# A second layer's in-projection computed once, feature-major, with its convolution taps on ScalarE and VectorE

**Profile.** One profiled execution on the slowest core, in us unless ns is written; L12 is line 12 of the kernel. 1 busy time (PEld: TensorE's weight loads), 2 busy tenths in 40 slices (PEclk: granted clock), 3 DMA queues, 4 the chain that ended last, 5 costly groups with the idle time before them and its releaser, 6 DMA issues.

```text
span 916.4 us, 9759 instructions
## 1 busy us (share of the span) xinstructions
PE 777.1 (85%) x3360; PEld 508.9 (56%) x3360; DVE 503.5 (55%) x785; ACT 365.6 (40%) x641; POOL 430.5 (47%) x381
## 2 busy tenths in 40 slices
PE   3998878979887756659979988499997999997998
PEld 1654434435443433447768965388766465654565
DVE  7359979999797968039314447944506101004433
ACT  1524533445344322236644535710224555553331
POOL 1117798779999999504432266000006223246400
PEclk9989998999999979779988976799898999999899
DMA  7000020002001002894452141000000000000001
GB/s 295 1 0 1 0 91 1 1 4 80 16 12 57 15 15 74 146 90 145 144 151 69 45 159 41 0 1 1 1 1 0 1 1 1 1 0 1 17 29 46
DMA packets 31997, 40.17 MB, mean 44 GB/s; under 512 B 19208, under 2 KB 25224, under 8 KB 31376
## 3 DMA queue, kind: packets, MB, share of 16 engines
q1 hardware_dynamic: 29456, 35.35, 14.4%
q0 software_dynamic: 2496, 4.24, 1.4%
HBM read 31.64 MB, written 11.91 MB: 48 GB/s over the span
## 4 chain that ended last, share of the span: by engine, by line
PE 57%; POOL 19%; DVE 14%; issue 6%; ACT 2%; DMA 0%; POOLq 0%; DVEq 0%; ACTq 0%; PEldq 0%
POOL tI L1680 11%; PE state L1304 6%; PE state L1434 5%; PE state L1314 4%; PE ps L1157 4%; PE ps L1355 3%; PE ps L1554 3%; PE state L1532 3%; POOL xs L1667 3%; POOL tI L1685 3%; PE state L1538 3%; PE state L1545 3%; PE state L1226 3%; PE state L1597 2%; PE state L1469 2%
## 5 line engine op out<-in xcount | busy, mean ns | idle before, releaser
L1680 POOL TENSOR_TENSOR tI<-tJ,tDE 128x512 f32<-128x512 f32 x128 | 161.9, 1290 | 44.4 <-ACT tJ L901 44.1
L1226 PE MATMUL state<-tK,fx 128*128 128x512 f32 x256 | 132.0, 640 | 30.4 <-DVE tK L544 28.8
L901 ACT ACTIVATE tJ<-state 128x1024 f32<-128x1024 f32 x64 | 65.3, 1022 | 133.5 <-DVE tK L530 127.2
L1157 PE MATMUL ps<-tC,wt 128*128 128x512 f32 x192 | 100.3, 646 | 1.2 <-ACT tC L871 0.8
L1226 PEld LDWEIGHTS state<-tK,fx 128*128 128x128 f32 x256 | 47.9, 202 | 95.8 <-DVE tK L544 51.8
L530 DVE TENSOR_TENSOR tK<-state,tFG 128x1024 f32<-128x1024 f32 x62 | 75.3, 1214 | 36.9 <-PE state L1226 19.5
L1240 PE MATMUL ps<-fx,tI 128*128 128x128 f32 x384 | 54.6, 298 | 36.6 <-POOL tI L1685 36.6
L1240 PEld LDWEIGHTS ps<-fx,tI 128*128 128x128 f32 x384 | 48.1, 153 | 58.0 <-POOL tI L1685 50.0
L537 DVE TENSOR_REDUCE ps<-tK 128x128 f32<-128x1024 f32 x64 | 78.3, 1224 | 1.1
L544 DVE TENSOR_TENSOR tK<-tFG,ps 128x1024 f32<-128x1024 f32 x64 | 77.7, 1215 | 1.1
L1750 POOL TENSOR_TENSOR tK<-tJ 128x512 f32<-128x512 f32 x28 | 34.6, 1267 | 80.7 <-PE ps L1554 65.8
(11 more groups left out here) (260 smaller groups left out, 1420.6 us busy)
## 6 DMA issues: line engine op xcount, KB each, us to landing
tBH<-experts SPq DMA_DIRECT2D x23, 514.5 KB, 3.6
xs<-blank SPq DMA_DIRECT2D x1, 2990.0 KB, 16.3
tBH<-xs SPq DMA_DIRECT2D x1, 2080.0 KB, 9.4
tA<-x SPq DMA_DIRECT2D x4, 512.0 KB, 6.8
tA<-x SPq DMA_DIRECT2D x1, 2048.0 KB, 7.6
tBH<-y SPq DMA_DIRECT2D x1, 2048.0 KB, 9.0
out<-tA SPq DMA_DIRECT2D x8, 256.0 KB, 2.1
tBH<-last SPq DMA_DIRECT2D x1, 1344.0 KB, 12.5
```

Of the source, the lines that this page charges most:

```text
L901: a.activation(copies[t % 2][:, hf * HALF:(hf + 1) * HALF], state[:, hf * HALF:(hf + 1) * HALF], ACT.Copy).then_inc(s(f"state_copied{hf}"), 1)
L1157: last = t_.matmul(ps[5 + n if g < 2 else 5][:], lhsT=fold0[:, tap * 3 * P + n * P:tap * 3 * P + (n + 1) * P], rhs=tC[:, g * SC + tap * P: ...
L1226: last = t_.matmul(state[:, c:c + SC], lhsT=F["nident"], rhs=outer[:, c:c + SC], start=False, stop=True, skip_group_check=True)
L1680: last = g.tensor_tensor(out, half(copies[t % 2], hf)[:, :, n * HD:(n + 1) * HD, :], q.unsqueeze(2).broadcast_to([P, H // 2, HD, HD]), ALU ...
```

**Starting point.**

| what | value |
|---|---|
| time, median of 3 runs | 912.03 us (910.0 to 916.39) |
| the profiled execution, its own time | 918.32 us |
| its span | 916.4 us |
| TensorE matmul busy | 777.1 us (85%) |
| VectorE busy | 503.5 us (55%) |
| ScalarE busy | 365.6 us (40%) |
| GpSimd busy | 430.5 us (47%) |
| chain that ended last | TensorE 57%, GpSimd 19%, VectorE 14%, issue 6%, ScalarE 2% |

**Reference program.**

```python
def _L1_attn_ref(u, ...):                     # u = xn, in_proj_w: 384 x 128
    z = rmsnorm(u, pre_norm_w) @ in_proj_w.T  # x2 | x1 | v, 128 features each
    zc = z.transpose(0, 2, 1)
    z_pre = conv_general_dilated(zc, short_w, padding=[(K - 1, 0)], feature_group_count=3 * D, ...)  # K = 3, D = 128
    z_pre = z_pre + short_b[None, :, None]
    x2, x1, v = jnp.split(z_pre, 3, axis=1)
    t = jnp.arange(Lc)
    h = jnp.sum(residues[:, :, None] * jnp.exp(log_poles * t[None, None, :]), axis=1)
    xv = x1 * v
    yconv = ...                               # causal convolution of xv with h, by FFT
    y = (yconv + xv * D_skip[None, :, None]) * x2
    y = y.transpose(0, 2, 1) @ out_proj_w.T + u
    ...                                       # rmsnorm and gated MLP
```

**Patch.** Each of x2, x1 and v is projected once per group by one 128 x 512 matmul from the plain weights, feature-major, into two alternating banks. ScalarE writes the newest tap with its bias into an accumulator in SBUF (start_taps); VectorE adds the other two taps straight from PSUM, in four pieces, since a tap reaches back into the group before (conv_taps). GpSimd multiplies x1 by v, TensorE transposes the product and ScalarE copies it to where the product stood before. x1 and v go through this while the following groups are normalised; the gate logits are done in two halves in the same loop; x2 goes through it between the groups of the long convolution. The folded weights and their multiplication, the halo columns and the bias rows go. The wait for the last weights moves to the experts.

```diff
-        znT, fold1 = tDE[:, 0:N + (K1 - 1) * P], tH[:, 0:K1 * 3 * P]
+        znT, x1_acc, v_acc = tDE[:, 0:N], tDE[:, N:2 * N], tK
...
-        xv_tm, xvT, x2T, y_tm = tI, tK, tI, tDE[:, 0:N]
-        half_v = [tDE[:, 6400 + n * 2 * P:6400 + (n + 1) * 2 * P] for n in range(3)]
-        half_1 = [tDE[:, 7168 + n * 2 * P:7168 + (n + 1) * 2 * P] for n in range(3)]
+        xv_tm, xvT, x2T, y_tm = tI, tK, tI, tDE[:, N:2 * N]
+
+        def taps_count(comp, n, of):
+
+            return 2 * n + (1 if comp == 2 else 2) if comp else 2 * of + n + 1
...
-                if i == NS // 2:
-
-                    dve.wait_ge(last_in, 16)
-                    v.tensor_tensor(fold1.rearrange("p (i n) -> p i n", i=K1),
-                                    V["inT"].unsqueeze(1).broadcast_to([P, K1, 3 * P]),
-                                    V["short"].rearrange("p (i n) -> p i n", i=K1),
-                                    ALU.mult).then_inc(s("fold_ready"), 1)
...
+            def conv_taps(comp, m, to, banks):
+
+                now, one_ago, two_ago = (V["staps"][:, comp * K1 + K1 - 1 - n:comp * K1 + K1 - n] for n in range(K1))
+
+                def add(out, z, w):
+                    return v.scalar_tensor_tensor(out=out, in0=z, scalar=w, in1=out, op0=ALU.mult, op1=ALU.add)
+
+                i = TURN_ORDER[m % NS]
+                c = i * SC
+                if m < NS:
+                    dve.wait_ge(s("taps_started"), taps_count(comp, m, NS))
+                if m == 1:
+                    past = banks[0].rearrange("p (t b c) -> p t b c", b=B, c=C)
+                    first = to[:, c:c + SC].rearrange("p (t b c) -> p t b c", b=B, c=C)
+                    last = add(first[:, 0, :, 1:C], past[:, ST - 1, :, 0:C - 1], one_ago)
+                elif m >= 2:
+                    past = banks[(m - 1) % 2]
+                    last = add(to[:, c:c + P], past[:, SC - P:SC], one_ago)
+                if m < NS:
+                    z = banks[m % 2]
+                    last = add(to[:, c + P:c + SC], z[:, 0:SC - P], one_ago)
+                link(last)
+                if m == 1:
+                    for t in range(2):
+                        last = add(first[:, t, :, 1:C], past[:, ST - 2 + t, :, 0:C - 1], two_ago)
+                    last.then_inc(s("taps_spilled"), 1)
+                elif m >= 2:
+                    last = add(to[:, c:c + 2 * P], past[:, SC - 2 * P:SC], two_ago)
+                    if m < NS:
+                        last.then_inc(s("taps_spilled"), 1)
+                if m < NS:
+                    last = add(to[:, c + 2 * P:c + SC], z[:, 0:SC - 2 * P], two_ago)
+                if m >= 1:
+                    last.then_inc(s("taps_added"), 1)
+
+            def gate_taps(m):
+                conv_taps(2, m, v_acc, [ps[0], ps[1]])
+                conv_taps(1, m, x1_acc, [ps[2], ps[3]])
+
...
-                if n == 4:
-                    dve.wait_ge(s("znT_ready"), 1)
-                    for t in range(K1 - 1):
-                        last = v.tensor_copy(halo1[:, t, :, 1:C], src1[:, t, :, 0:C - 1])
-                    last.then_inc(s("halo_ready"), 1)
+                if n >= 2:
+                    gate_taps(n - 2)
             scale_xn1(NS - 1)
-
-            def bias_pair(m):
-
-                dve.wait_ge(s("z_done"), m + 1)
-                if m >= 3:
-                    dve.wait_ge(s("xv_ready"), m - 2)
...
-            for m in range(T // 2 + 1):
-                if m < T // 2:
-                    bias_pair(m)
-                if m >= 1:
-                    gate_pair(m - 1)
+            for m in range(NS - 2, NS + 1):
+                gate_taps(m)
 
...
             v.memset(seen[:, 0:N // 2:C], 0.0).then_inc(s("seen_ready"), 1)
+            for m in range(NS + 1):
+                conv_taps(0, m, x2T, [ps[0], ps[1]])
             dve.wait_ge(s("exp_ready"), 2)
...
-                dve.wait_ge(s("x2_ready"), i + 1)
+                dve.wait_ge(s("taps_added"), 3 * NS)
...
+            def start_taps(comp, m, to, banks):
+                c = TURN_ORDER[m] * SC
+                act.wait_ge(s("taps_done"), taps_count(comp, m, NS))
+                a.activation(to[:, c:c + SC], banks[m % 2], ACT.Identity, bias=V["shortb"][:, comp:comp + 1],
+                             scale=V["staps"][:, comp * K1 + K1 - 1:comp * K1 + K1]).then_inc(s("taps_started"), 1)
+
+            def take_xv(i):
+                act.wait_ge(s("gated_turned"), i + 1)
+                a.activation(xv_tm[:].rearrange("p (n t) -> p t n", t=T)[:, T - (i + 1) * ST:T - i * ST, :],
+                             ps[6 + i % 2].rearrange("p (t n) -> p t n", t=ST), ACT.Copy).then_inc(s("xv_ready"), 1)
+
+            for n in range(NS + 2):
                 if n < NS:
                     i = TURN_ORDER[n]
                     act.wait_ge(s("xn_turned"), NS + n + 1)
-                    a.activation(tC[:, i * SC:(i + 1) * SC], ps[4 + n % 2][:], ACT.Copy).then_inc(s("xnT_ready"), 1)
-                if n >= 1:
+                    a.activation(tC[:, i * SC:(i + 1) * SC], ps[4][:], ACT.Copy).then_inc(s("xnT_ready"), 1)
+                if 1 <= n <= NS:
                     i = TURN_ORDER[n - 1]
                     act.wait_ge(s("zn_turned"), n)
-                    a.activation(znT[:, (K1 - 1 + i * ST) * P:(K1 - 1 + (i + 1) * ST) * P], ps[6 + (n - 1) % 2][:],
+                    a.activation(znT[:, i * SC:(i + 1) * SC], ps[5][:],
                                  ACT.Copy, scale=V["pre_w"]).then_inc(s("znT_ready"), 1)
+                if n >= 2:
+                    start_taps(2, n - 2, v_acc, [ps[0], ps[1]])
+                    start_taps(1, n - 2, x1_acc, [ps[2], ps[3]])
+                if n >= 5:
+                    take_xv(n - 5)
+            for i in range(NS - 3, NS):
+                take_xv(i)
...
-            for i in range(NS):
-                act.wait_ge(s("x2_done"), i + 1)
-                a.activation(x2T[:, i * SC:(i + 1) * SC], ps[i % 2][:], ACT.Identity,
-                             bias=V["shortb"][:, 0:1]).then_inc(s("x2_ready"), 1)
+            for m in range(2):
+                start_taps(0, m, x2T, [ps[0], ps[1]])
             for k in range(NS):
                 act.wait_ge(s("conv_done"), k + 1)
-                a.activation(y_tm[:, k * SC:(k + 1) * SC], ps[(2 + k) % 4][:], ACT.Copy).then_inc(s("conv_out"), 1)
+                a.activation(y_tm[:, k * SC:(k + 1) * SC], ps[2 + k % 2][:], ACT.Copy).then_inc(s("conv_out"), 1)
+                if k + 2 < NS:
+                    start_taps(0, k + 2, x2T, [ps[0], ps[1]])
...
+            def project1(comp, m, banks):
+                i = TURN_ORDER[m]
+                if m >= 2:
+                    pe.wait_ge(s("taps_spilled"), taps_count(comp, m - 2, NS - 1))
+                t_.matmul(banks[m % 2], lhsT=V["inT"][:, comp * P:(comp + 1) * P], rhs=znT[:, i * SC:(i + 1) * SC],
+                          start=True, stop=True).then_inc(s("taps_done"), 1)
+
+            def turn_gated(i):
+                pe.wait_ge(s("gated_xv"), i + 1)
+                if i >= 2:
+                    pe.wait_ge(s("xv_ready"), i - 1)
+                for j in range(ST):
+                    last = t_.transpose(ps[6 + i % 2][:, (ST - 1 - j) * P:(ST - j) * P],
+                                        v_acc[:, (i * ST + j) * P:(i * ST + j + 1) * P], ident)
+                last.then_inc(s("gated_turned"), 1)
+
+            for n in range(NS + 2):
                 if n < NS:
                     i = TURN_ORDER[n]
                     pe.wait_ge(s("xn_ready"), NS + n + 1)
-                    if n >= 2:
-                        pe.wait_ge(s("xnT_ready"), NS + n - 1)
+                    if n >= 1:
+                        pe.wait_ge(s("xnT_ready"), NS + n)
...
                     last.then_inc(s("xn_turned"), 1)
-                if n >= 1:
+                if 1 <= n <= NS:
                     i = TURN_ORDER[n - 1]
                     pe.wait_ge(s("zn_ready"), n)
-                    if n >= 3:
-                        pe.wait_ge(s("znT_ready"), n - 2)
+                    if n >= 2:
+                        pe.wait_ge(s("znT_ready"), n - 1)
...
                     last.then_inc(s("zn_turned"), 1)
-            pe.wait_ge(s("halo_ready"), 2)
-            pe.wait_ge(s("fold_ready"), 2)
-            for m in range(T // 2):
-                pe.wait_ge(s("znT_ready"), min(m // 2 + 2, NS))
-                if m >= 4:
-                    pe.wait_ge(s("z_out"), m - 3)
-                for n in range(2):
-                    t = 2 * m + 1 - n
-                    for tap in range(K1):
-                        c = (tap * 3 + 1) * P
-                        last = t_.matmul(ps[m % 4][:, n * 2 * P:(n + 1) * 2 * P], lhsT=znT[:, (t + tap) * P:(t + tap + 1) * P],
-                                         rhs=fold1[:, c:c + 2 * P], start=tap == 0, stop=tap == K1 - 1)
-                last.then_inc(s("z_done"), 1)
...
-            pe.wait_ge(s("xv_ready"), T // 2)
```

(104 more changed lines are left out.)

**Forecast.** It took TensorE's folded projections to set the order before the change, and VectorE's work and waits to pace the first stage after it. Gains of 3 us there and 9 in the second stage: 912 less 12 is 900 us, range 887 to 914.

**After the run.** New time over old: 1.017, so slower.

The changed kernel takes 930.11 us (median of 4 runs, 923.71 to 931.87) against 913.59 us (median of 4, 910.0 to 916.39): a ratio of 1.017 (of the means) with a 95% interval of 1.0108 to 1.0233. It is slower by 1.7%, where 900 us was forecast.

The account below looks back on a forecast made before the run.

Parts of the forecast that it names:

- The wait for ScalarE: In every x1-v group, VectorE waits from the end of scaling to ScalarE's copy, then two activations: 2.6 us in all.
- The six groups: First six of eight groups in the x1-v stage: 7.1 us each, 43 us together.
- Normalising and scaling: VectorE's work on each group of the x1-v stage before the taps: stays at about 1.6 us.
- the stretch that the forecast names for it: 584.58 to 596.62 us in the profile before, taken as eight groups of normalising and scaling at about 1.6 us each.
- Taps: VectorE's four tap pieces per component, 1,024 columns: 1.45 us with starts, 2.9 us for x1 and v.
- The end of the stage: End of the x1-v stage: 13 us for the last two groups, 3 us for GpSimd's last product, its transposes and copy.
- The last two groups: Last two groups of the x1-v stage, with half the gate logits ahead of a projection: 13 us.
- The way to the other side that the forecast named: First stage: TensorE at the lower clock, VectorE slowed beside GpSimd; 9 us a group, 917 us in all; slower 0.12.
- The second stage: x2 inside the long convolution, about 2.85 us a group; second product with x2 30.5 us after chunk sums, 9 us gained.
- the router's picks: VectorE work behind the x2 taps in the second stage, formerly hidden: 7.2 us.

**Why the prediction was wrong.**

**Main cause of the outcome.** In the x1-v stage (from the first normalising to the transposes of the product of x1 and v) VectorE stood idle for 33.4 us in eight waits, because the order of its instructions puts the taps of a group right behind the normalising and scaling of the two groups after it, and TensorE must transpose what these have just made before it projects the group that the taps belong to. The stage grew from 64.6 to 83.6 us, more than the whole loss of 13.6 us between the two profiled spans. Moving only VectorE's taps one group later cut the wait to 7.6 us, the stage to 56.4 us and the time from 930.1 to 905.1 us, 1.1% below the kernel before (915.3 us in the same series).

**Where the forecast lost its time.** It was to gain 12 us, 3 of them before the transposes of the product and 9 behind the chunk sums; between the two profiled spans 13.6 us were lost. Up to those transposes the changed kernel is 17.3 us later instead of 3 earlier; from the chunk sums to the experts it gains 1.7 us instead of 9.

**The wait for ScalarE was foreseen, and sized wrongly with the rest of the group.** The forecast counted 7.1 us a group: 1.6 for normalising and scaling, 2.6 of waiting, 2.9 for the taps. Measured were 10.0 us (four groups between 599.0 and 639.0): 2.7, 3.9 and 3.4. This is the step that failed. The six groups were to take 43 us and took 55.5 (583.5 to 639.0), the first two of them 7.8 us each, before GpSimd's products began.

- Waiting, +1.3 us. In the one of these groups in which TensorE ran at the higher of its two clock levels the wait was 2.42 us, near the 2.6 of the forecast; from 599 to 640 us it was granted 0.67 on average, after idling 5 us in each group, and the wait was 3.84 to 3.98. With idle TensorE filled by useless matmuls the clock in the same four groups rose to 1.00 and the wait fell back to 2.42 us. That 2.6 came so near is partly luck. The forecast summed TensorE's transposes and two ScalarE activations and left out the projection. On the chain of waits stand the transposes (0.60 us in that group), the projection's two passes (0.88) and one activation (0.79): the projection's input was copied a group earlier, so the newer group's copy runs beside it. The two passes took 1.72 us where the clock was low and 0.88 where it was high, as the two levels of 1.2 and 2.4 GHz have it.
- Normalising and scaling, +1.1 us. (The 1.6 us is right for the trace before, 1.63 from one group to the next; the stretch that the forecast names for it ends at TensorE's projection and gives 1.5.) Four normalising instructions took 2.05 us beside GpSimd's product and 1.10 us with the product left out. The trace shows one of the four held for 1.29 us, as long as the product, and the others at their usual 0.34. The Trainium skill's page "SBUF — State Buffer", section "Who interferes with whom", says that a VectorE instruction of this kind (tensor_scalar) can run in a mode that uses a pair of ports it shares with GpSimd, and that whichever issues first then has the pair for its whole instruction while the other blocks. The trace agrees: the product began at 609.06 us, the next piece at 609.15, and that piece took 1.286 us, to 610.44, where the product ended at 610.35; the median is 0.336.
- Taps, +0.5 us. Pieces of 128, 256 and 384 columns took 0.35, 0.48 and 0.61 us, and four of them, 1,024 columns, 1.70 us from start to start, where the estimate was 1.45.

**The end of the stage was to take 16 us and took 25.** The last two groups were to take 13 us, with half of the gate logits ahead of a projection, and took 18.8 (639.0 to 657.8), with waits of 3.7 and 7.5 us; what stands behind them, the last product with its transposes and copy, was to take 3 and took 6.2, the last taps among it. The two halves of the gate logits (6.63 and 3.69 us, at a clock of 0.60 over 640 to 664 us) stand in TensorE's stream ahead of the last projection and of the last transposes of the product.

**The way to the other side that the forecast named came true, and went further.** It said that TensorE at the lower clock and VectorE slowed beside GpSimd would bring a group to 9 us and the time to 917 us, and gave slower 0.12. (By its own sum, 1.9 us more in eight groups makes 915.) Both did happen; a group came to 10.0 us. The forecast called TensorE half idle in this stage and had GpSimd's product in each group; both costs belonged in the likeliest case, not in the rival.

**The second stage was right in direction, and its starting point was misread.** The forecast put the second product with x2 at 30.5 us behind the chunk sums, against 39.3 in the kernel before: 9 us gained. But the row of the profile before that it takes for the second product, at 694.87 us, begins with the sixth of eight; the first began at 691.87, and the second came 36.9 us behind the chunk sums. So the forecast's own terms gave 6.4 us, and 2.4 were measured, from 36.9 to 34.5 (for the first product from 36.3 to 33.9). One group of x2 goes round in 3.43 us, not 2.85, and the router's picks, 7.2 us, stand behind it as said. The way from the first product to the experts grew by 0.7 us: TensorE's second 16 transpose instructions now wait 4.96 us for VectorE's products and take 3.64 us, at a clock of 0.53. With the x2 half alone the kernel took 912.4 us against 915.3, ratio 0.9983 (0.9951 to 1.0014): its gain is not measurable.

**What to carry to other kernels.**

When work moves from one engine to a ring of three, count the round trip of one tile and ask what each engine does meanwhile; if the answer is "waits", the stage costs the sum of the engines, not the largest. The cure tried here is one line: let the last engine of the ring work one tile further behind, which is free while its input and its buffers allow it. And TensorE, where it is to idle half of a stage, should be priced at the lower clock as well (0.67 here), and a VectorE instruction like the normalising one that starts beside a GpSimd tensor operation at the length of that operation (1.29 us here instead of 0.34). A row of the chain of waits is no count of instructions: where the first of a series matters, read it from the timeline.

**What the runs showed that was not expected.**

Useless work made the kernel faster: 50 extra matmul instructions in TensorE's idle time brought it from 930.1 to 920.5 us (against the kernel before, from a ratio of 1.017 to 1.0066), by a granted clock of 1.00 instead of 0.67 over the same four groups. In the kernel with the later taps the clock was 0.90 over its groups from 598.0 to 615.8 us without any filler; TensorE was busy for 12.6 us of these 17.9, against 19.7 of 40.0 in the changed kernel. What a filler would still gain there was not tried. GpSimd's product delayed VectorE in whole instructions: beside it one 128x128 normalising piece of four was 1.29 us long and the others 0.34, nothing between.
